# One reciprocal and one run of four normalisations per slot in an attention kernel

**Trace summary.** One profiled execution on the slowest core, in us unless ns is written; L12 is line 12 of the kernel. 1 busy time (PEld: TensorE's weight loads), 2 busy tenths in 40 slices (PEclk: granted clock), 3 DMA queues, 4 the chain that ended last, 5 costly groups with the idle time before them and its releaser, 6 DMA issues. The chain is left out here.

```text
span 3944.8 us, 61975 instructions
## 1 busy us (share of the span) xinstructions
PE 3720.6 (94%) x21540; PEld 2996.6 (76%) x21540; DVE 2525.7 (64%) x5812; ACT 2586.6 (66%) x5267; POOL 2236.3 (57%) x2321
## 2 busy tenths in 40 slices
PE   7999995999999999996999999999999996999998
PEld 5777774777777777775888888888888885777776
DVE  6888874777777777773444444444444443788885
ACT  6888883888888888883444444444444442788886
POOL 6777765677776776751434334333333333777774
PEclk9999997999999999997999999999999998999999
DMA  1111112000101001002000000000000001111110
GB/s 63 57 57 44 52 33 74 22 25 20 33 25 33 20 25 33 12 17 88 9 19 20 19 19 19 20 19 30 27 19 20 19 11 57 36 46 50 57 49 33
DMA packets 143245, 131.41 MB, mean 33 GB/s; under 512 B 6256, under 2 KB 141552, under 8 KB 142960
## 3 DMA queue, kind: packets, MB, share of 16 engines
q1 hardware_dynamic: 142960, 127.56, 10.0%
HBM read 93.99 MB, written 33.55 MB: 32 GB/s over the span
## 5 line engine op out<-in xcount | busy, mean ns | idle before, releaser
L666 DVE TENSOR_TENSOR L_pT<-L_pT_ps,L_pT 128x512 fp32r<-128x512 f32 x1024 | 703.2, 687 | 292.2 <-ACT L_pT L529 288.5
L414 POOL TENSOR_SCALAR L_probs<-L_probs,L_row_recip 128x512 f32<-128x512 f32 x1024 | 695.7, 693 | 197.9 <-DVE L_row_recip L660 191.1
L1282 POOL TENSOR_TENSOR L_a<-L_a_full,L_a 128x512 fp32r<-128x512 f32 x256 | 335.3, 1310 | 819.8 <-ACT L_a_full L1331 819.6
L520 ACT ACTIVATE L_probs<-L_probs,L_row_shift 128x512 f32<-128x512 f32 x1024 | 734.8, 718 | 92.5 <-DVE L_row_shift L651 76.9
L529 ACT ACTIVATE L_pT<-L_pT_ps 128x512 fp32r<-128x512 f32 x1024 | 609.8, 596 | 201.7 <-PE L_pT_ps L848 201.0
L865 PE MATMUL L_oT_ps<-L_pT,L_v_sb 128*128 128x512 f32 x2048 | 695.9, 422 | 18.4 <-ACT L_oT_part L505 17.3
L848 PEld LDWEIGHTS L_pT_ps<-L_ident,L_probs 128*128 128x128 f32 x4096 | 496.6, 141 | 241.5 <-DVE L_pT L666 130.6
L848 PE MATMUL L_pT_ps<-L_ident,L_probs 128*128 128x128 f32 x4096 | 629.8, 277 | 35.7 <-DVE L_pT L666 27.1
L651 DVE CUSTOM_DVE_ANT_0 L_probs<-L_scores_ps,L_mask 128x512 f32<-128x512 f32 x1024 | 643.4, 684 | 0.0
L1329 ACT ACTIVATE L_a<-L_a_full 128x512 fp32r<-128x512 f32 x256 | 161.9, 632 | 665.7 <-DVE L_a_full L1445 665.5
L829 PE MATMUL L_scores_ps<-L_kT,L_qT 64*128 64x512 f32 x3072 | 441.9, 412 | 42.2 <-DVE L_hT L599 15.2
(11 more groups left out here) (154 smaller groups left out, 5935.3 us busy)
## 6 DMA issues: line engine op xcount, KB each, us to landing
L_x_sb<-x SPq DMA_DIRECT2D x64, 512.0 KB, 4.0
L_res<-x SPq DMA_DIRECT2D x64, 512.0 KB, 3.9
x<-L_res SPq DMA_DIRECT2D x48, 512.0 KB, 2.9
L_adj_sb<-adj SPq DMA_DIRECT2D x48, 256.0 KB, 5.1
out<-L_res SPq DMA_DIRECT2D x16, 512.0 KB, 3.0
L_adj_sb<-adj_t SPq DMA_DIRECT2D x16, 256.0 KB, 4.4
L_probs<-L_qkv SPq DMA_DIRECT2D x2, 768.0 KB, 7.0
L_probs<-L_qkv SPq DMA_DIRECT2D x1, 1536.0 KB, 8.7
```

Source lines behind the costliest of these rows:

```text
L414: nc.gpsimd.tensor_scalar(part, part, row_recip[:, h % 4, q:q + 1], 1.0, ALU.mult, ALU.mult,).then_inc(probs_ready, 1)
L520: nc.scalar.activation(part, part, ACT.Exp, bias=row_shift[:, h % 4, q:q + 1], scale=-1.0, accum_out=row_sum[:, h % 4, q:q + 1],).then_inc ...
L666: nc.vector.tensor_tensor(pT[LO][:, t], pT_ps[:, t % 2], exact(pT[HI][:, t]), ALU.subtract).then_inc(pT_lo, 1)
L1282: nc.gpsimd.tensor_tensor(a_sb[LO][:, t], a_full[:, t], exact(a_sb[HI][:, t]), ALU.subtract).then_inc(tanh_lo, 1)
```

**Old kernel.**

- time, median of 3 runs: 3944.57 us (3942.77 to 3946.03)
- profiled execution: 3946.52 us, span 3944.8 us
- TensorE matmul busy: 3720.6 us, 94%
- VectorE busy: 2525.7 us, 64%
- ScalarE busy: 2586.6 us, 66%
- GpSimd busy: 2236.3 us, 57%
- layer 0, about 130 to 750 us: TensorE busy 557.06 of 620 us
- layer 1, about 750 to 1900 us: TensorE busy 1080.48 of 1150 us
- layer 3, about 3300 to 3944 us: TensorE busy 580.82 of 644 us

**Reference program.**

```python
h = jnp.maximum(_layernorm(x, axis=-1), 0.0)
x = x + attention(h, adj)          # layers 0, 1, 3; layer 1 normalises h once more (mu, var, gamma, beta)
# attention, for each head:
sim = jnp.einsum('bhid,bhjd->bhij', q, k) * scale
sim = jnp.where(adjacency_mask[:, None, :, :], sim, neg)
attn = jax.nn.softmax(sim, axis=-1)
out = jnp.einsum('bhij,bhjd->bhid', attn, v)
return out.reshape(...) @ Wo + bo
```

**Modification.**

`recip` and `normalise` lose their argument for the half of the slot. VectorE takes one reciprocal over the sums of all four tiles, at the place of the later of the two before, and GpSimd multiplies the four tiles in one run behind it. In GpSimd's slot `residual` now stands ahead of the multiplications and `output_lo` behind all of them; before, each stood between the two halves.

```diff
-                def normalise(j, group, a):
-
-                    pool.wait_ge(recip_done, 2 * (2 * j + group) + a + 1)
-                    for h, q, _ in tiles_of(j, group)[2 * a:2 * a + 2]:
+                def normalise(j, group):
+
+                    pool.wait_ge(recip_done, 2 * j + group + 1)
+                    for h, q, _ in tiles_of(j, group):
                         part = probs[:, h % 4, q]
                         nc.gpsimd.tensor_scalar(
                             part, part, row_recip[:, h % 4, q:q + 1], 1.0, ALU.mult, ALU.mult,
...
                     elif exists(j - 1):
                         output_sum(j - 1)
-                    if exists(j + 1):
-                        normalise(j + 1, a, 0)
                     if a == 0 and (j + 1) % PAIRS == 0 and exists(j):
                         residual(j // PAIRS)
+                    if exists(j + 1):
+                        normalise(j + 1, a)
                     if a == 1 and exists(j - 1):
                         output_lo(j - 1)
-                    if exists(j + 1):
-                        normalise(j + 1, a, 1)
...
-                def recip(j, group, a):
-
-                    at, part = (2 * j + a) % 4, slice(2 * group, 2 * group + 2)
-                    dve.wait_ge(exp_done, 4 * (2 * j + group) + 2 * a + 2)
+                def recip(j, group):
+
+                    at, part = slice(2 * j % 4, 2 * j % 4 + 2), slice(2 * group, 2 * group + 2)
+                    dve.wait_ge(exp_done, 4 * (2 * j + group) + 4)
                     nc.vector.reciprocal(row_recip[:, at, part], row_sum[:, at, part]).then_inc(recip_done, 1)
...
                         for n in range(4):
                             mask_scores(j + 1, a, n)
-                    if exists(j + 1):
-                        recip(j + 1, a, 0)
                     chunk("k", 0)
                     chunk("q", 1)
                     pT_rest(h, 0)
...
                     pT_rest(h, 2)
                     if exists(j + 1):
-                        recip(j + 1, a, 1)
+                        recip(j + 1, a)
```

More of the change, by code:

```diff
@@ L470, in _ @@
                 for group in range(2):
-                    for a in range(2):
-                        normalise(0, group, a)
+                    normalise(0, group)
                 for h in range(LAST):
@@ L730, in _ @@
                     mask_scores(0, 1, n)
-                for a in range(2):
-                    recip(0, 0, a)
+                recip(0, 0)
                 for chunk in BEFORE[6:7]:
                     front(chunk)
-                for a in range(2):
-                    recip(0, 1, a)
+                recip(0, 1)
                 for chunk in BEFORE[7:]:
```

**Forecast.** The prediction took TensorE to set the pace of the attention layers, in short waits inside each slot. 22 us of later centring less 2 us absorbed, nothing back for the reciprocals: 3944.6 + 20 = 3964 us, range 3948 to 3972.

**Outcome.** The kernel now needs 1.1% more time.

The kernel after takes 3986.65 us (median of 4 runs, 3985.96 to 3990.17) against 3943.67 us before (4 runs): ratio 1.0111, 95% interval 1.0094 to 1.0129. It is 43 us slower, twice the 20 us of the prediction and outside its range.

The account below looks back on a forecast made before the run.

Parts of the forecast that it names:

- the transposes would not wait for the later probabilities: Attention slots: first two tiles ready at 1289.4, early enough for the next transposes; before, these waited for GpSimd 0.6 us.
- the saved reciprocals give nothing back: VectorE ahead of kT or qT subtraction: 256 reciprocals removed, 38 us of engine time, none expected back; idle time grows instead.
- the centring is 1.55 us late in 14 batches, 22 us: Eight-head layer, every fourth pair: GpSimd finishes the oT subtraction 1.55 us late, so VectorE's wait grows, 14 x 1.55 = 22 us.
- the added wait is the whole cost: Eight-head loop: VectorE's longer wait for the centring, 22 us, was the only cost added, less 2 us.
- what the slot absorbs: Slots of the eight-head loop: 2 us taken off the 22 us of added wait.
- The prediction's other side: VectorE: removed reciprocals stand on the round, 38 us come off and outweigh 22 us, 3929 us; faster by over 0.2%: 0.10.

**Why the prediction was half right.**

**The main cause.** The change makes GpSimd start the centring of each later batch about 1.6 us later in the eight-head layer. VectorE waits for it, with the subtractions that TensorE needs behind that wait. This is paid twice: VectorE's wait grew from 33.7 to 56.5 us (+22.8 us), and behind the longer gap TensorE's granted clock fell from 2.4 to 1.2 GHz for some microseconds, so that the same 21540 matmuls were busy for 3742.7 us instead of 3720.6 (+22.1 us). The two make 44.9 us, against 43 us between the medians and 40.1 us between the two profiled executions, in which TensorE idled 4.8 us less at other places. Holding up the centring by 1.37 us in the kernel before, with nothing of the change in it, cost 42.1 us.

**That the transposes would not wait for the later probabilities: right.** They waited for GpSimd's multiplications 1.1 us in the whole run, against 0.6 us before. With only the oT subtraction (the GpSimd instruction right ahead of the centring in the kernel after) moved behind it, and the single reciprocal and the run of four kept, the kernel took 3949.74 us against 3941.20 before, a loss of 8.5 us instead of 43.

**That the saved reciprocals give nothing back: right.** The early one stood ahead of an idle time of VectorE, which grew. With the subtraction moved, where the clock stayed up behind 11 of 14 gaps, VectorE's waits for ScalarE ahead of kT and qT came to 117.3 us over the whole run, against 95.3 before. That kernel has all of the saving and still is not faster than before.

**That the centring is 1.55 us late in 14 batches, 22 us: right.** Measured 22.8 us, 1.63 us a batch.

**That the added wait is the whole cost: wrong.** This is the step that failed. The prediction had the direction and the place, but it added only the 22 us of wait, took 2 off for what the slot absorbs, and put 3964 us, where 3986.65 was measured. The lower clock behind the longer gap was a term that it put at nothing. The wait itself did cost its length: TensorE's idle time ahead of the transposes grew from 27.1 to 49.9 us, by as much as VectorE's wait, and its idle time in all from 224.2 to 242.2 us (span less busy time), close to the predicted 20. What came on top is busy time. In one slot that was read, the longer wait took TensorE's gap from 0.75 to 2.36 us, and the 4 us behind it ran at 0.57 of the full clock where they had run at 1.00. There four transposes took 1.08 us instead of 0.66, and twelve score matmuls 2.78 us instead of the 1.66 us that they take at the full clock. Over the 14 batches the busy time grew by 22.1 / 14 = 1.6 us each, as much as the wait itself. The Trainium skill, TensorE: Matmul & The Clock Gate, section "HAM oscillation — how this bites in real kernels", describes a loop in which a wait ahead of each round throttles TensorE again, so that the transition is paid in every round and not once. This trace agrees: the clock fell behind 14 of 14 gaps.

**What shows that the clock is a cost of its own.** With six unneeded matmuls put into each of the 14 gaps of the kernel after, VectorE's wait stayed (3.56 us), the clock stayed up behind 11 of 14 gaps, and the time fell to 3969.92 us: 28.7 us over the kernel before instead of 43. That is 14 us back, not the full 22; the three falls that remain, at about 1.5 us each, explain some 5 of the other 8 us, and 3 stay open. The 1.5 us is the difference between rounds of one batch with the same wait: with the centring of the kernel before held up by 0.69 us, a round took 72.57 us where the clock stayed up, 0.69 more than the 71.88 before, and 74.11 us where it fell. And the price of a late centring in the kernel before was uneven: 0.69 us late cost 14.7 us and the clock fell behind 4 of 14 gaps, 1.37 us late cost 42.1 us and it fell behind 13.

**The prediction's other side,** 38 us off from the reciprocals, had no ground in any run.

**What to carry to other kernels.**

When a change merges small operations on an engine off the critical path, look at what stands next in that engine's order: here the work that suffered was neither of the merged operations but the centring behind them, and moving one 1.28 us instruction behind it removed four fifths of the loss. When a wait ahead of TensorE grows, price it twice: the wait, and the matmuls behind it at half the clock. Read the granted clock behind the gaps that exist already before taking a wait at its own length. The trace of the kernel before had such a warning: near the end of the eight-head layer TensorE waits 1.88 us, and the clock falls behind it (timeline, then the window behind the gap).

```profile
1788.25 0.75 PE L865 MATMUL L_oT_ps<-L_pT,L_v_sb 128*128 128x512 f32 x2 [1.88 <-ACT L_oT_part L505]
```

```profile
1788.25:1792.25 4.00, 4.00 (x15) 0.57 0.00 0
```

**What the runs showed of the hardware.**

Whether the granted clock falls behind a gap did not follow from the gap's length alone. In the profiled executions of these six kernels, ahead of the transposes that wait for the centring, it fell behind none of 14 gaps of 0.71 to 0.75 us, some of those between 0.94 and 1.43 us (3, 3 and 4 of 14), 13 of 14 of about 2.08 us and all 14 of about 2.35 us. At the start of two layers of the kernel before it stayed at 1.00 in the 4 us behind gaps of 2.36 us. So in this loop a gap near one microsecond costs its length each time and the lower clock only now and then.
